# The last chunk of a gated recurrence: its own row buffer, its own logits bank, and a router that is moved up

## Chip, cores and metric

The kernel runs as one program on 1 core of a Trainium2 chip. The metric is the device time of one execution in microseconds (us). Five engines work side by side: TensorE (PE in the profile, its weight loads PEld), VectorE (DVE), ScalarE (ACT), GpSimd (POOL) and SyncE (SP, which here only issues DMAs). Each engine has its own instruction stream, in order; streams are tied together by semaphores that are counted up and waited for.

## The reference

One model layer over 8 x 1024 tokens of width 128: a long-convolution mixer, a mixture of 16 experts, a gated recurrence, and the same 16 experts again, each with a layer norm in front and a residual. The change lies where the recurrence ends and routes its rows to the second expert stage:

```
z = sigmoid(x_in @ Wz + bz);  h_tilde = x_in @ Wh + bh
a, b = 1 - z, z * h_tilde
h[t] = a[t] * h[t-1] + b[t]                  # along the sequence
x = x + (silu(x_n @ W2 + b2) + h) @ Wo + bo  # the new rows
# then, as the front of the expert stage:
score = softmax(layernorm(x) @ Wg + bg)      # 16 experts
gate, idx = max(score), argmax(score)
pos = running count of earlier tokens with the same expert; kept if pos < 512
```

A kept row goes to slot 512 * idx + pos of a table in HBM, from which the experts read.

## The kernel before

The recurrent stage (`build_recurrent`) cuts the 8192 tokens into NC = 16 chunks of 512 (four tiles of 128 tokens) and runs them as a software pipeline: every engine has its own `step(c, par)`, par being the parity of the chunk, two steps at each end are written out (four on SyncE, VectorE and GpSimd), the middle ones are a hardware loop. Inside a step the 512 channels of the recurrence are four blocks m = 0 to 3.

In the order of the data, for chunk c and block m: TensorE forms the z gate (into bank pZ) and the h candidate (pH); ScalarE takes the tanh of z and makes a and z; VectorE forms b (`gate`, L2000) and runs the recurrence (`scan`, L2008); GpSimd adds the skip path (`total`, L1756, into SF); ScalarE and VectorE split the sum into a rounded part and a rest (`high_sum` L1911, `low_sum` L1986); TensorE multiplies by Wo (`down`, L1795, into pY). When all four blocks are in, ScalarE adds the bias (`output`, L1915), TensorE transposes back (`transpose_out`, L1837), and VectorE adds the residual rows (`new_rows`, L1991). The residual is in the buffer R, where SyncE has put it (`residual`, L1702); SyncE later stores the new rows (`store`, L1712).

Behind that stands the router of the chunk (class `Router`): `dve_norm` (layer norm of the new rows), `pe_transpose` (L242), `act_transposed` (L261), `pe_logits` (L248, bank pS), `dve_onehot` (L270 to L278), `act_tanh` (L283), `pe_counts` (L290 and L293, bank pS), `dve_slots` (L305 to L316: gate value and slot numbers) and `pool_send` (L329: four indirect DMAs by GpSimd, 128 rows each, from R to the slot table). Router of chunk c - 2 is spread over step c.

Three things tie the end of the stage together. R has two buffers, by parity: the residual rows of chunk 15 go where those of chunk 13 were, so SyncE waits until chunk 13's rows are stored and its four sends are done. All logits and counts share one bank, pS, so the order in the streams keeps them apart. And the stage ends with a barrier of all engines, behind which SyncE loads the experts' rows from the slot table (`e_rows`, L1328); GpSimd reaches the barrier only when every send is done. Before the barrier SyncE also issues the first four weight loads of the experts (L1273 and L1274, 256 KB each), after the residual of chunk 15 in its stream.

In this document a step and its chunk are named as total(15, 3): chunk 15, block 3.

Of the kernel before, what the change touches and what calls it, by code (L numbers as in the profile page):

```python
# [184 lines left out]
class Router:  # L185
# [3 lines left out]
    def __init__(self, nc, ctx, n, bufs, R, w, slots, tables, pT, pL, pC, scalar_norm):  # L189
# [6 lines left out]
        self.pL = pL[:, 0:n * NE].rearrange("p (j e) -> p j e", e=NE)  # L196
        self.pC = pC[:, 128:128 + n * NE]
        self.pD = pC[:, 256:256 + NE]
# [11 lines left out]
        self.sent = [sem(f"r_sent{k}") for k in range(bufs)]  # L210

    STEPS2 = 5
    STEPS3 = 8

# [30 lines left out]
    def pe_logits(self, pe, r):  # L245
        pe.wait_ge(self.xt, r + 1)
        for j in range(self.n):
            last = pe.matmul(self.pL[:, j, :], self.XNT[:, P * j:P * j + P], self.w["gate"][:], start=True, stop=True)  # L248
        last.then_inc(self.lg_ps, 1)
# [13 lines left out]
    def dve_onehot(self, dve, r):  # L263
# [21 lines left out]
    def pe_counts(self, pe, r):  # L285

        pe.wait_ge(self.onehot, r + 1)
        n, oh, t = self.n, self.oh, self.t
        for k in range(n):
            pe.matmul(self.pC[:, NE * k:], t["tri16"][:] if k == 0 else t["ones16"][:], oh[:, 0:NE * (n - k)],  # L290
                      start=k == 0, stop=k == n - 1)
        for k in range(n):
            last = pe.matmul(self.pD, t["ones16"][:], oh[:, NE * k:NE * k + NE], start=k == 0, stop=k == n - 1)  # L293
        last.then_inc(self.count_ps, 1)

    def dve_slots(self, dve, r, par):
# [4 lines left out]
        q, over = lg[:, 2], lg[:, 3]  # L301
        dve.wait_ge(self.exped, r + 1)
        dve.wait_ge(self.count_ps, r + 1)

# [5 lines left out]
        ch.link(nc.vector.tensor_tensor(q, self.pC.rearrange("p (j e) -> p j e", e=NE), wide(self.base[:]), ALU.add))  # L310
        ch.step(nc.vector.tensor_tensor(self.base[:], self.base[:], self.pD, ALU.add))
# [12 lines left out]
    def pool_send(self, pool, r, par, tiles=None):  # L324
# [1294 lines left out]
def build_recurrent(nc, weights, x, by_token, out, slots, keep, loads):  # L1619
# [8 lines left out]
    with ExitStack() as ctx:  # L1628
# [10 lines left out]
        R = sb("rows", [P, 2, CT, ROW])  # L1639
# [10 lines left out]
        rt = Router(nc, ctx, CT, 2, R, keep["gatew"], slots, keep["tables"], pX, pS, pS, False)  # L1650
# [27 lines left out]

        def first(c):
# [8 lines left out]
        def _(sp):  # L1688
# [9 lines left out]
            def residual(c, par):  # L1698
# [3 lines left out]
                sp.dma_start(R[:, par, :, 0:D], one(xin, c)).then_inc(r_landed[par], 16)  # L1702
# [31 lines left out]
        def _(pool):  # L1734
# [23 lines left out]
            def step(c, par):  # L1758
# [26 lines left out]
            for c in range(NC - 3, NC):  # L1785
                rt.pool_send(pool, c, c % 2, range(CT))
# [4 lines left out]
        def _(pe):  # L1791
# [48 lines left out]
            def step(c, par):  # L1840
                for m in range(EC):
# [13 lines left out]
                    if exists(c - 2):  # L1855
# [4 lines left out]
                        elif m == 1:  # L1860
                            pe.wait_ge(sl, EC * c)
                            rt.pe_logits(pe, c - 2)
                        elif m == 3:
# [4 lines left out]
                    gate_block(c, par, m, WH, pH[m % 2], h_ps)  # L1868
                    if m == 1 and exists(c - 1):
# [21 lines left out]
        def _(act):  # L1891
# [25 lines left out]
            def step(c, par):  # L1917
                for m in range(EC):
# [16 lines left out]
                    if m == 2 and exists(c - 2):  # L1935
# [146 lines left out]
```

## Time and profile before

| | us |
|---|---|
| three runs | 1169.9, 1171.9, 1172.62 |
| median | 1171.9 |
| profiled execution, its own time | 1168.58 |
| its span, first to last instruction | 1166.8 |
| around the span | 1.78 |
| TensorE busy | 988.1 (85% of the span) |
| VectorE busy | 912.8 (78%) |
| mean granted TensorE clock | 0.919 |

The span is that of one execution under the profiler. Busy shares are means over stages with different limits: in the recurrent stage's middle TensorE is busy all the time, at its end and between the stages hardly at all. The granted clock is a share of the full 2.4 GHz; its other level is 1.2 GHz, 0.50.

### The profile page before, as it was taken

How to read it: one execution, taken by the hardware profiler on the slowest of the kernel's cores; microseconds unless marked ns; L12 is line 12 of the kernel's file. 1: busy time of each engine (PE TensorE's matmuls, PEld its weight loads, DVE VectorE, ACT ScalarE, POOL GpSimd, SP SyncE). 2: the span in 40 equal slices, each digit the busy share in tenths (PEclk: the TensorE clock that was granted, in tenths of full speed). 3: DMA queues.
4: the chain of work that ended last, by engine and by line, in shares of the span. 5: the costliest groups of instructions: out<-in, count | busy, mean ns of one | idle time of the engine just before them, and what ended most of it. 6: DMA issues, size and time to landing. Idle time of an engine off the chain costs nothing. (4 is left out here: it accounts for less than half of the span.)

```text
span 1166.8 us, 21208 instructions
## 1 busy us (share of the span) xinstructions
PE 988.1 (85%) x6702; PEld 822.7 (71%) x6702; DVE 912.8 (78%) x2512; ACT 687.7 (59%) x1190; POOL 409.1 (35%) x374
## 2 busy tenths in 40 slices
PE   3999686687259992999999999999999999349995
PEld 2889686676247771788888888888888888237773
DVE  5887889588359995757888888888888977649994
ACT  1655662377259993665555565555555564139993
POOL 1323200057700003232434445444344333314767
PEclk9999888788579997899999999999999999669997
DMA  5569998632153343101011111101111100252231
GB/s 140 114 150 205 164 186 153 194 115 93 47 195 101 117 135 134 41 17 28 15 41 43 43 45 43 39 14 38 38 38 41 34 22 22 68 179 84 89 100 38
DMA packets 120045, 99.20 MB, mean 85 GB/s; under 512 B 8677, under 2 KB 104869, under 8 KB 119992
## 3 DMA queue, kind: packets, MB, share of 16 engines
q1 hardware_dynamic: 110572, 84.65, 28.5%
q0 software_dynamic: 8192, 12.71, 3.8%
q10 hardware_dynamic: 1228, 1.19, 0.3%
q8 instruction: 26, 0.43, 0.2%
q14 instruction: 27, 0.22, 0.1%
HBM read 64.20 MB, written 38.67 MB: 88 GB/s over the span
## 5 line engine op out<-in xcount | busy, mean ns | idle before, releaser
L1756 POOL TENSOR_TENSOR b_sf<-b_h,b_sk 128x512 f32<-128x512 f32 x64 | 88.0, 1375 | 244.1 <-DVE b_h L2008 244.1
L1795 PE MATMUL b_pH<-b_xih,b_Wh_high 128*128 128x512 f32 x256 | 103.8, 406 | 0.0
L1506 DVE TENSOR_TENSOR e_htl<-e_hf,e_hth 128x512 fp32r<-128x512 f32 x128 | 86.1, 688 | 19.9 <-ACT e_hth L1455 19.8
L1795 PE MATMUL b_pH<-b_xih,b_Wh_low 128*128 128x512 f32 x256 | 100.3, 392 | 0.0
L1795 PE MATMUL b_pZ<-b_xih,b_Wz_high 128*128 128x512 f32 x256 | 100.0, 391 | 0.0
L1795 PE MATMUL b_pZ<-b_xih,b_Wz_low 128*128 128x512 f32 x256 | 99.8, 390 | 0.0
L1795 PE MATMUL b_pH<-b_xil,b_Wh_high 128*128 128x512 f32 x256 | 99.8, 390 | 0.0
L1795 PE MATMUL b_pZ<-b_xil,b_Wz_high 128*128 128x512 f32 x256 | 99.6, 389 | 0.0
L1454 ACT ACTIVATE e_hf<-e_pH,cols 128x512 f32<-128x512 f32 x128 | 93.4, 730 | 6.4 <-PE e_pH L1384 6.2
L1370 POOL DMA_INDIRECT out<-e_o,e_token x64 | 74.9, 1171 | 60.0 <-DVE e_o L1517 43.8
L1924 ACT ACTIVATE b_z<-b_pZ,b_bz 128x512 f32<-128x512 f32 x64 | 44.2, 691 | 85.1 <-PE b_pZ L1795 78.2
L1455 ACT ACTIVATE e_hth<-e_pH,cols 128x512 fp32r<-128x512 f32 x128 | 93.9, 734 | 0.0
L1911 ACT ACTIVATE b_sh<-b_sf 128x512 fp32r<-128x512 f32 x64 | 40.1, 626 | 88.6 <-POOL b_sf L1756 88.1
L329 POOL DMA_INDIRECT slots<-b_rows,r_idx x64 | 71.7, 1120 | 52.9 <-DVE r_idx L316 37.8
L1743 POOL DMA_INDIRECT b_xb<-x,place x32 | 35.3, 1103 | 154.5 <-issue 131.4
L409 POOL DMA_INDIRECT slots<-o_rows,place x64 | 62.9, 982 | 50.6 <-DVE place L614 31.0
L851 PE MATMUL pV<-W,XNT 128*128 128x256 f32 x576 | 78.1, 285 | 0.0
L1193 PE MATMUL pY<-VG,toep 128*128 128x64 f16 (+4 forms) x1920 | 58.3, 192 | 23.1 <-issue 11.5
L1193 PEld LDWEIGHTS pY<-VG,toep 128*128 128x128 f16 x1920 | 57.7, 102 | 24.1 <-ACT VG L1209 12.0
L851 PEld LDWEIGHTS pV<-W,XNT 128*128 128x128 f32 x576 | 74.3, 193 | 0.2
L1986 DVE TENSOR_TENSOR b_sl<-b_sf,b_sh 128x512 fp32r<-128x512 f32 x64 | 43.9, 686 | 34.2 <-ACT b_sh L1911 33.1
L1904 ACT ACTIVATE b_xf<-b_pU,cols 128x512 f32<-128x512 f32 x64 | 43.6, 682 | 33.4 <-PE b_pU L1795 33.3
(307 smaller groups left out, 2888.8 us busy)
## 6 DMA issues: line engine op xcount, KB each, us to landing
toep<-filt_rows SPq DMA_DIRECT2D x8, 1408.0 KB, 13.8
slots<-empty SPq DMA_DIRECT2D x8, 1056.0 KB, 14.1
w1f<-in_L_ffn_W SPq DMA_DIRECT2D x32, 256.0 KB, 2.9
w2f<-in_L_ffn_W SPq DMA_DIRECT2D x32, 256.0 KB, 2.8
e_rows<-slots SPq DMA_DIRECT2D x2, 3696.0 KB, 14.0
toep<-filt_rows SPq DMA_DIRECT2D x8, 736.0 KB, 9.9
U<-in_L_attn_a_u SPq DMA_DIRECT2D x8, 512.0 KB, 4.3
o_rows<-in_L_attn_a_u SPq DMA_DIRECT2D x8, 512.0 KB, 4.8
```

The costliest lines, as they stand in the source:

```text
L329: pool.indirect_dma_start(out=self.slots, out_offset=bass.IndirectOffsetOnAxis(ap=self.idx[:, par, j:j + 1], axis=0), in_=self.R[:, par, j ...
L409: pool.indirect_dma_start(out=slots, out_offset=bass.IndirectOffsetOnAxis(ap=idx[:, N * b + j:N * b + j + 1], axis=0), in_=R[:, N * b + j, ...
L851: last = pe.matmul(to, XNT[:, b % 2, xp, P * j + k:P * j + k + P], W[:, wp, D + TC * k:D + TC * k + TC], start=False, stop=k == 2 and (xp, ...
L1193: last = pe.matmul(pY[r][:, c, B * d:], slots[r][:, c, k, x0 - P * d:x0 - P * d + P], VG[:, r, v, c, 0:B * (TB - d)], start=d == 0 and (k, ...
L1370: pool.indirect_dma_start(out=out, out_offset=bass.IndirectOffsetOnAxis(ap=token[:, par, j:j + 1], axis=0), in_=O[:, par, j, :], in_offset ...
L1454: act.activation(HF[:, k, :], pH[k % 2][:], ACT.Relu, bias=bias)
L1455: act.activation(HT[0][:, par, k, :], pH[k % 2][:], ACT.Relu, bias=bias).then_inc(h_high, 1)
L1506: nc.vector.tensor_tensor(HT[1][:, par, k, :], HF[:, k, :], f32(HT[0][:, par, k, :]), ALU.subtract).then_inc(h_low, 1)
L1756: pool.tensor_tensor(SF[:, m, :], H[:, par, m, :], SK[:, par, m, :], ALU.add).then_inc(s_done, 1)
L1795: last = pe.matmul(dst, w[i], x[j], start=start and n == 0, stop=stop and n == len(PARTS) - 1)
L1924: act.activation(Z[:, m, :], pZ[:], ACT.Tanh, scale=0.5, bias=bz2[:, m:m + 1]).then_inc(z_read, 1)
L1986: nc.vector.tensor_tensor(S[1][:, m, :], SF[:, m, :], f32(S[0][:, m, :]), ALU.subtract).then_inc(sl, 1)
```

## The change

The residual of chunk 15 gets a third buffer of R (`row_buffer`), so SyncE issues it without the waits on chunk 13's store and sends; the four weight loads that stand behind it in SyncE's stream come forward with it. The sends of chunk 15 still count on the semaphore of the odd chunks. The logits and counts of chunk 15 go to bank pZ (`late`), all others stay in pS (`bank`). The last sum of the recurrence, total(15, 3), moves from GpSimd to VectorE. In the last step, 15, the router of chunk 13 is moved: its logits stand ahead of z(15, 1) and not of h(15, 1), its one-hot behind scan(15, 0) and not scan(15, 1), its counts ahead of the transposes of chunk 14, its slots behind scan(15, 2) and not scan(15, 3); the new rows of chunk 14 stand behind scan(15, 1). In the tail, the logits of chunk 14 stand ahead of the last quarter of down(15), `output(15)` ahead of tanh(14), and new_rows(15) ahead of slots(14). In every chunk `dve_slots` now waits for the counts only where they are read, and for the one-hot at its head.

```diff
-    def __init__(self, nc, ctx, n, bufs, R, w, slots, tables, pT, pL, pC, scalar_norm):
+    def __init__(self, nc, ctx, n, bufs, R, w, slots, tables, pT, pL, scalar_norm, last, late):
...
+    def sums(self, r):
+        bank = self.late if isinstance(r, int) and r == self.last else self.bank
+        return (bank[:, 0:self.n * NE].rearrange("p (j e) -> p j e", e=NE), bank[:, 128:128 + self.n * NE],
+                bank[:, 256:256 + NE])
...
         dve.wait_ge(self.exped, r + 1)
-        dve.wait_ge(self.count_ps, r + 1)
-
+        dve.wait_ge(self.onehot, r + 1)
         ch.link(nc.vector.tensor_scalar(q, lg[:, 1], -1.0, 1.0, ALU.mult, ALU.add))
...
         nc.vector.reciprocal(self.R[:, par, :, C_GATE], self.sm[:, 6, :])
-        ch.link(nc.vector.tensor_tensor(q, self.pC.rearrange("p (j e) -> p j e", e=NE), wide(self.base[:]), ALU.add))
+        dve.wait_ge(self.count_ps, r + 1)
+        ch.link(nc.vector.tensor_tensor(q, pC.rearrange("p (j e) -> p j e", e=NE), wide(self.base[:]), ALU.add))
...
-        R = sb("rows", [P, 2, CT, ROW])
+        R = sb("rows", [P, 3, CT, ROW])
...
+        def row_buffer(c, par):
+            return 2 if isinstance(c, int) and c == NC - 1 else par
...
                 if exists(c - 2):
-                    sp.wait_ge(stored[par], turn(c, par))
-                    sp.nop(nofuse=True)
-                    sp.wait_ge(rt.sent[par], CT * turn(c, par))
+                    if row_buffer(c, par) == par:
+                        sp.wait_ge(stored[par], turn(c, par))
+                        sp.nop(nofuse=True)
+                        sp.wait_ge(rt.sent[par], CT * turn(c, par))
                     residual(c, par)
...
-                    total(c, par, m)
+                    if not (isinstance(c, int) and c == NC - 1 and m == EC - 1):
+                        total(c, par, m)
...
                     gate_block(c, par, m, WH, pH[m % 2], h_ps)
+                    if last(c) and m == 0:
+                        pe.wait_ge(rt.done, NC - 3)
+                        rt.pe_logits(pe, c - 2)
+                    elif last(c) and m == 1:
+                        rt.pe_counts(pe, c - 2)
...
             down(NC - 1, range(EC - 1))
+            pe.wait_ge(rt.done, NC - 2)
+            rt.pe_logits(pe, NC - 2)
             down(NC - 1, [EC - 1])
-            rt.pe_logits(pe, NC - 2)
             rt.pe_counts(pe, NC - 2)
+            pe.wait_ge(rt.xt, NC - 1)
             transpose_out(NC - 1)
             rt.pe_transpose(pe, NC - 1)
+            pe.wait_ge(z_read, EC * NC + 1)
             rt.pe_logits(pe, NC - 1)
...
+            output(NC - 1)
             rt.act_tanh(act, NC - 2)
-            output(NC - 1)
...
+                    if last(c):
+                        if m == 0:
+                            rt.dve_onehot(dve, c - 2)
+                        elif m == 1:
+                            new_rows(c - 1, 1 - par)
+                        else:
+                            rt.dve_slots(dve, c - 2, par)
 
                 gate(c, EC - 1)
+                if last(c):
+                    scan(c, par, EC - 1)
+                    dve.wait_ge(scan_done, EC * NC + EC)
+                    dve.wait_ge(s_done, EC * NC - 1)
+                    nc.vector.tensor_tensor(SF[:, EC - 1, :], H[:, par, EC - 1, :], SK[:, par, EC - 1, :], ALU.add
+                                            ).then_inc(s_done, 1)
+                    low_sum(c, EC - 2)
+                    low_sum(c, EC - 1)
+                    return
...
-            low_sum(NC - 1, EC - 1)
             rt.dve_onehot(dve, NC - 2)
+            new_rows(NC - 1, 1)
             rt.dve_slots(dve, NC - 2, 0)
-            new_rows(NC - 1, 1)
             rt.dve_onehot(dve, NC - 1)
-            rt.dve_slots(dve, NC - 1, 1)
+            rt.dve_slots(dve, NC - 1, row_buffer(NC - 1, 1))
```

VectorE at the end of step 15, before. L1986 is `low_sum`, L2000 `gate`, L2008 `scan`; from L305 on it is slots(13).

```order
L1986 TENSOR_TENSOR b_sl<-b_sf,b_sh 128x512 [waits b_sh]
L2000 SCALAR_TENSOR_TENSOR b_bb<-b_pH,cols,b_z 128x512 [waits b_a_ready,b_h_ps]
L2008 SCALAR_TENSOR_TENSOR b_h<-b_a,b_h,b_bb 128x512 [waits b_scan_done,b_b_done]
L2000 SCALAR_TENSOR_TENSOR b_bb<-b_pH,cols,b_z 128x512 [waits b_a_ready,b_h_ps]
L1986 TENSOR_TENSOR b_sl<-b_sf,b_sh 128x512 [waits b_sh]
L2008 SCALAR_TENSOR_TENSOR b_h<-b_a,b_h,b_bb 128x512 [waits b_scan_done,b_b_done]
L305 TENSOR_SCALAR r_lg<-r_lg 128x64 [waits r_count_ps_4,r_exped_4]
L306 RECIPROCAL r_lg<-r_lg 128x64 [waits r_small_4]
```

The same place in the changed kernel. L324 is the last instruction of slots(13), L2027 `gate`, L2035 `scan`, L2073 the moved sum, L2012 `low_sum`, L276 the head of onehot(14).

```order
L323 TENSOR_TENSOR r_lg<-r_lg,r_oh 128x64 [waits r_small_4]
L324 TENSOR_REDUCE r_idx<-r_lg 128x4 [waits r_small_4]
L2027 SCALAR_TENSOR_TENSOR b_bb<-b_pH,cols,b_z 128x512 [waits b_a_ready,b_h_ps]
L2035 SCALAR_TENSOR_TENSOR b_h<-b_a,b_h,b_bb 128x512 [waits b_scan_done,b_b_done]
L2073 TENSOR_TENSOR b_sf<-b_h,b_sk 128x512 [waits b_s_done,b_scan_done]
L2012 TENSOR_TENSOR b_sl<-b_sf,b_sh 128x512 [waits b_sh] x2
L276 TENSOR_TENSOR r_lg<-b_pS,gate_b 128x64 [waits r_lg_ps_4]
L277 TENSOR_REDUCE r_sm<-r_lg 128x4 [waits r_small_4]
```

Slots(13) went ahead of the last gate and scan; the last sum came in behind that scan, and both last `low_sum` follow it.

TensorE in the tail, before. Three L1795 rows are one quarter of down(15); L248 is the logits and L290 the head of the counts of chunk 14.

```order
L1795 MATMUL b_pY<-b_sh,b_Wo_low 128x512
L1795 MATMUL b_pY<-b_sh,b_Wo_high 128x512 [waits b_sl,b_sh]
L1795 MATMUL b_pY<-b_sl,b_Wo_high 128x512
L1795 MATMUL b_pY<-b_sh,b_Wo_low 128x512
L248 MATMUL b_pS<-gate_w,r_xnt 128x16 [waits r_xt_4]
L248 MATMUL b_pS<-gate_w,r_xnt 128x16 x3
L290 MATMUL b_pS<-r_oh,t_tri 128x64 [waits r_onehot_4]
```

The same place in the changed kernel (L1813 `down`, L253 logits, L297 counts).

```order
L1813 MATMUL b_pY<-b_sh,b_Wo_low 128x512
L253 MATMUL b_pS<-gate_w,r_xnt 128x16 [waits r_xt_4,r_done_4]
L253 MATMUL b_pS<-gate_w,r_xnt 128x16 x3
L1813 MATMUL b_pY<-b_sh,b_Wo_high 128x512 [waits b_sl,b_sh]
L1813 MATMUL b_pY<-b_sl,b_Wo_high 128x512
L1813 MATMUL b_pY<-b_sh,b_Wo_low 128x512
L297 MATMUL b_pS<-r_oh,t_tri 128x64 [waits r_onehot_4]
```

The logits of chunk 14 stand between the third and the last quarter of down(15).

SyncE from the store of chunk 12 on, before. L1712 is `store`, L1702 `residual`, L1273 and L1274 the weight loads.

```order
L1712 DMA out<-b_rows 128x4x128 [waits b_rows_ready]
L1702 DMA b_rows<-by_token 128x4x128 [waits b_stored0,r_sent0_4,b_r_landed0]
L1712 DMA out<-b_rows 128x4x128 [waits b_rows_ready]
L1702 DMA b_rows<-by_token 128x4x128 [waits b_stored1,r_sent1_4,b_r_landed1]
L1273 DMA w1f<-in_L_ffn_W 128x512
L1274 DMA w2f<-in_L_ffn_W 128x4x128
```

And in the changed kernel (L1728 `store`, L1718 `residual`, L1281 and L1282 the weight loads).

```order
L1728 DMA out<-b_rows 128x4x128 [waits b_rows_ready]
L1718 DMA b_rows<-by_token 128x4x128 [waits b_stored0,r_sent0_4,b_r_landed0]
L1728 DMA out<-b_rows 128x4x128 [waits b_rows_ready]
L1718 DMA b_rows<-by_token 128x4x128 [waits b_r_landed1]
L1281 DMA w1f<-in_L_ffn_W 128x512
L1282 DMA w2f<-in_L_ffn_W 128x4x128
```

Only the waits of the second `residual`, that of chunk 15, have changed: the store and the sends of chunk 13 are gone from them. That of chunk 14 keeps its own.

## Rows read from the trace of the kernel before

**Rows 1.** The chain of waits, its first long piece: start us, us, what.
```profile
1032.08 2.74 DMA e_rows<-slots
```

**Rows 2.** Timeline of SyncE: start us, us to issue, engine, line, DMA.
```profile
981.12 0.38 SPq L1702 DMA_DIRECT2D b_rows<-by_token  x1
...
1007.16 0.38 SPq L1702 DMA_DIRECT2D b_rows<-by_token  x1
1007.58 1.25 SPq L1273 DMA_DIRECT2D w1f<-in_L_ffn_W  x1
...
1032.08 0.34 SPq L1328 DMA_DIRECT2D e_rows<-slots  x1
```

**Rows 3.** Timeline of GpSimd: start us, us, instruction, idle time before it and its releaser.
```profile
997.22 1.26 POOL L1756 TENSOR_TENSOR b_sf<-b_h,b_sk 128x512 f32<-128x512 f32 x1 [2.66 <-DVE b_h L2008]
...
1004.86 1.03 POOL L329 DMA_INDIRECT slots<-b_rows,r_idx  x1 [0.30 <-issue]
1009.89 0.97 POOL L329 DMA_INDIRECT slots<-b_rows,r_idx  x1 [4.01 <-DVE r_idx L316]
...
1013.72 0.97 POOL L329 DMA_INDIRECT slots<-b_rows,r_idx  x1 [0.30 <-issue]
1025.36 0.97 POOL L329 DMA_INDIRECT slots<-b_rows,r_idx  x1 [10.67 <-DVE r_idx L316]
```

**Rows 4.** Timeline of VectorE, columns as in rows 3.
```profile
984.69 0.68 DVE L1991 TENSOR_TENSOR b_rows<-b_pX,b_rows 128x512 f32<-128x512 f32 x1
...
990.54 0.68 DVE L1986 TENSOR_TENSOR b_sl<-b_sf,b_sh 128x512 fp32r<-128x512 f32 x1
991.14 0.74 DVE L2000 SCALAR_TENSOR_TENSOR b_bb<-b_pH,cols,b_z 128x512 f32<-128x512 f32 x1
...
993.12 0.73 DVE L2000 SCALAR_TENSOR_TENSOR b_bb<-b_pH,cols,b_z 128x512 f32<-128x512 f32 x1
...
997.05 0.17 DVE L305 TENSOR_SCALAR r_lg<-r_lg 128x64 f32<-128x64 f32 x1
...
1000.16 0.68 DVE L1986 TENSOR_TENSOR b_sl<-b_sf,b_sh 128x512 fp32r<-128x512 f32 x1
...
1010.12 0.69 DVE L1991 TENSOR_TENSOR b_rows<-b_pX,b_rows 128x512 f32<-128x512 f32 x1 [0.99 <-DMA b_rows<-by_token]
...
1021.06 0.22 DVE L278 TENSOR_TENSOR r_oh<-r_lg,r_sm 128x64 bf16<-128x64 f32 x1
1021.87 0.20 DVE L305 TENSOR_SCALAR r_lg<-r_lg 128x64 f32<-128x64 f32 x1 [0.58 <-PE b_pS L293]
...
1024.38 0.22 DVE L316 TENSOR_REDUCE r_idx<-r_lg 128x4 int32<-128x64 f32 x1
```

**Rows 5.** Timeline of TensorE, columns as in rows 3.
```profile
1000.99 0.77 PE L1795 MATMUL b_pY<-b_sh,b_Wo_high 128*128 128x512 f32 x1 [3.97 <-DVE b_sl L1986]
...
1002.41 1.72 PE L248 MATMUL b_pS<-gate_w,r_xnt 128*128 128x16 f32 x8
...
1006.14 1.09 PE L1837 MATMUL b_pX<-ident,b_yt 128*128 128x128 f32 x4
```

**Rows 6.** Timeline of ScalarE, columns as in rows 3.
```profile
1005.10 0.67 ACT L1915 ACTIVATE b_yt<-b_pY,cols 128x512 f32<-128x512 f32 x1
```

**Rows 7.** Stretches: length, busy us per engine, granted TensorE clock, DMA share, GB/s.
```profile
994.00:997.00 3.00, 0.91 (x3) 0.48 (x3) 1.75 (x2) 1.11 (x2) 0.55 (x1) 1.00 0.00 0
...
1001.00:1004.00 3.00, 3.00 (x11) 2.71 (x11) 0.00 (x0) 0.00 (x0) 2.38 (x3) 0.50 0.04 10
...
1008.00:1016.00 8.00, 0.09 (x1) 0.09 (x2) 6.33 (x35) 0.00 (x0) 3.88 (x4) 0.50 0.83 238
```

**Rows 8.** DMA issues of 940 to 1035 us: KB each, median us to landing.
```profile
b_rows<-by_token SPq DMA_DIRECT2D x3, 256.0 KB, 3.1
```

**Rows 9.** Instructions on tile b_rows: ns min/median/max; last line: landing of its DMAs.
```profile
L329 POOL DMA_INDIRECT slots<-b_rows,r_idx x64: 970/982/1597, 579.1 to 1029.2; - x64
...
DMA to landing us min/median/max: 2.1/2.6/5.4
```

More of the change, by code:

```diff
@@ L195, in __init__ @@
         self.pT = pT
-        self.pL = pL[:, 0:n * NE].rearrange("p (j e) -> p j e", e=NE)
-        self.pC = pC[:, 128:128 + n * NE]
-        self.pD = pC[:, 256:256 + NE]
+        self.last, self.bank, self.late = last, pL, late
         self.XN = sb("r_xn", [P, n, D])
@@ L246, in pe_logits @@
         pe.wait_ge(self.xt, r + 1)
+        pL, _, _ = self.sums(r)
         for j in range(self.n):
-            last = pe.matmul(self.pL[:, j, :], self.XNT[:, P * j:P * j + P], self.w["gate"][:], start=True, stop=True)
+            last = pe.matmul(pL[:, j, :], self.XNT[:, P * j:P * j + P], self.w["gate"][:], start=True, stop=True)
         last.then_inc(self.lg_ps, 1)
@@ L288, in pe_counts @@
         n, oh, t = self.n, self.oh, self.t
+        _, pC, pD = self.sums(r)
         for k in range(n):
-            pe.matmul(self.pC[:, NE * k:], t["tri16"][:] if k == 0 else t["ones16"][:], oh[:, 0:NE * (n - k)],
+            pe.matmul(pC[:, NE * k:], t["tri16"][:] if k == 0 else t["ones16"][:], oh[:, 0:NE * (n - k)],
                       start=k == 0, stop=k == n - 1)
         for k in range(n):
-            last = pe.matmul(self.pD, t["ones16"][:], oh[:, NE * k:NE * k + NE], start=k == 0, stop=k == n - 1)
+            last = pe.matmul(pD, t["ones16"][:], oh[:, NE * k:NE * k + NE], start=k == 0, stop=k == n - 1)
         last.then_inc(self.count_ps, 1)
@@ L1677, in placed, with last @@
             return 16 * (c - par + 3)
+        def row_buffer(c, par):
+            return 2 if isinstance(c, int) and c == NC - 1 else par
+        def last(c):
+            return isinstance(c, int) and c == NC - 1
         def first(c):
@@ L1859, in step @@
                             rt.pe_transpose(pe, c - 2)
-                        elif m == 1:
+                        elif m == 1 and not last(c):
                             pe.wait_ge(sl, EC * c)
                             rt.pe_logits(pe, c - 2)
-                        elif m == 3:
+                        elif m == 3 and not last(c):
                             rt.pe_counts(pe, c - 2)
@@ L1934, in step @@
                         high_sum(c - 1, EC - 1)
-                    if m == 2 and exists(c - 2):
+                    if m == (1 if last(c) else 2) and exists(c - 2):
                         rt.act_tanh(act, c - 2)
@@ L2014, in step @@
                 for m in range(EC - 1):
-                    if m == 2 and exists(c - 1):
+                    if m == 2 and exists(c - 1) and not last(c):
                         new_rows(c - 1, 1 - par)
@@ L2030, in step @@
                             low_x(c + 1, 1 - par, 2)
-                        if exists(c - 2):
+                        if exists(c - 2) and not last(c):
                             rt.dve_onehot(dve, c - 2)
-                gate(c, EC - 1)
+                    if last(c):
[5 more added lines that the diff above has]
+                            rt.dve_slots(dve, c - 2, par)
+                gate(c, EC - 1)
+                if last(c):
[7 more added lines that the diff above has]
+                    return
                 low_sum(c, EC - 2)
```

23 lines of the change are left out of this document (13 added, 10 removed).

## The prediction

> **What bounds the kernel now.** I read the chain of waits first, for where the change can reach the end of the kernel at all. Its first long piece is the load of the experts' rows from the slot table [rows 1], and SyncE issues that load at 1032.08, right behind the barrier [rows 2]. So whatever lets the recurrent stage end earlier moves everything behind the barrier forward by as much; the expert stage takes nothing else from here. Then the engines' timelines, backward from the barrier. GpSimd's last four sends, those of chunk 15, start at 1025.36 [rows 3], 0.76 behind the last instruction of slots(15) on VectorE, which ends at 1024.60 [rows 4]. Slots(15) hangs on the new rows of chunk 15, at 1010.12, by a chain in which one engine waits for the next: 14.48 us from new_rows(15) to the end of slots(15). And new_rows(15) waited 0.99 for the DMA of its residual [rows 4]. SyncE issued that DMA only at 1007.16 [rows 2], because it waits for the four sends of chunk 13, the last of which GpSimd issued at 1004.86 for 1.03 us [rows 3]. The stretches show the engines mostly idle here, with TensorE's granted clock down from 1.00 (2.4 GHz) to 0.50 (1.2 GHz) from 1001 on, after TensorE had done nothing from 997 to 1001 [rows 5, 7]. No engine is the bound; a row of waits is.
>
> **The change, part by part.** All times are those of the profiled execution. I ask when new_rows(15) can start, and what it costs from there.
>
> The residual of chunk 15 goes out right behind that of chunk 14, issued at 981.12 [rows 2], so it is there some 20 us before it is wanted: this wait goes. What is late next is the sum chain of chunk 15 itself, which I rebuild from where VectorE's order changes.
>
> New_rows(14) comes forward past onehot(13) and now waits for its own residual, which keeps the wait on chunk 12's sends: issued at 981.12, 3.1 to landing [rows 8], so 984.22 instead of 984.69 [rows 4]. Queued behind it on VectorE is the whole of step 15. The landing has gone from 2.1 to 5.4 [rows 9], so the ends are 983.2 and 986.5; I take the median of this end of the stage, as the row of the same DMA.
>
> From 984.22: new_rows and norm 5.85 (984.69 to 990.54) to 990.07; low_sum, gate and scan of block 2, 2.58 (990.54 to 993.12) to 992.65; slots(13), now here, 3.11 (997.05 to 1000.16; GpSimd's sum runs beside its start as it did before) to 995.76; the last gate and scan 1.98 (991.14 to 993.12) to 997.74 [rows 4]. The moved sum is an operation that VectorE has not done: its nearest row is low_sum, same shape, two operands from SBUF, 0.68 [rows 4]; GpSimd's took 1.26 [rows 3]. I take 0.68 plus 0.1 until the scan is seen as done, as the shape is the same, and keep 0.4 to 1.3 as its ends: 998.52. Low_sum of block 2 is queued behind it: 0.68, to 999.20, and TensorE starts 0.15 later (1000.84 to 1000.99) [rows 4, 5], at 999.35. That is the price of the move: before, this part of down(15) was done by 997 [rows 7]. The last low_sum and its ScalarE half run under TensorE's work.
>
> TensorE: a quarter of down(15) 1.42 (1000.99 to 1002.41), the logits of chunk 14 1.72, another quarter 1.42: 1003.91; transposes 1.09 [rows 5]; ScalarE's output between them 0.67 [rows 6]; three hand-offs of 0.15 as above: new_rows(15) starts at 1006.1. I take the rows at the lower clock: before, TensorE did 0.91 us of work in 994 to 997, the third quarter of down(15), nothing until 1000.99, and then stood at 0.50; now that quarter too waits until 999.35, so TensorE is idle for longer. Output(15) ahead of tanh(14) saves what the order held back before: the sum was complete about when the logits began, 1002.41 [rows 5], and output began at 1005.10 [rows 6]. Onehot(14) and counts(14) lie beside the last quarter and output; if that cover is gone they cost some tenths.
>
> So new_rows(15) goes from 1010.12 to about 1006.1: 4.0 us. The rest of the chain is the same instructions, with one wait less: L305 no longer waits for the counts, 0.58 idle [rows 4]; it can follow L278 (end 1021.28) instead of starting at 1021.87: 0.55. Slots(14) now stands behind new_rows(15) and lies under the transposes and logits of chunk 15, which need VectorE late: the last of onehot(15)'s seven short instructions starts 10.94 behind new_rows(15) (1010.12 to 1021.06), its first, at 0.25 each (an estimate from 0.22 and a hand-off), about 9.4. Norm and slots(14) fill 5.85 + 2.73 (1021.87 to 1024.60) = 8.6 of it [rows 4]. Chunk 15 in pZ is what allows this: nobody has to have read pS. The earlier count wait in the other fifteen chunks changes nothing, since TensorE is the bound there. The moved logits, one-hot and counts of chunk 13 change places within the same sum on TensorE, and VectorE has waits there to put them in.
>
> GpSimd is the check on this sum. Slots(14) ends at 1006.1 + 8.6 = 1014.7, its sends start 0.76 later, and four take 4.80 (1009.89 to 1013.72 plus 0.97), with 0.30 to the next [rows 3]: free at 1020.6. Slots(15) ends at 1024.60 - 4.55 = 1020.05, sends due at 1020.8. So GpSimd is just free, with 0.2 in hand.
>
> Sum: 4.0 + 0.55 = 4.55, say 4.6 us earlier, to 1164.0 on the profiled execution (1168.58). That execution lies 3.3 below the median of the three runs, 1171.9; the forecast stands on the median: 1171.9 - 4.6 = 1167.3. With the ends of the residual (gain 1.0 more, 2.3 less), of the sum (0.4 more, 0.5 less) and of the hand-offs (nothing or double, 0.45 either way) all on one side the gain is 1.3 to 6.5, 1165.4 to 1170.6: this is the forecast's own range.
>
> **The rivals.**
>
> *GpSimd's sends become the bound.* The sends of chunks 14 and 15 now follow one another, and those of chunk 14 run beside onehot(15) and slots(15). If VectorE holds them up, each taking the longest seen, 1.597, instead of 0.97 [rows 9], the last ones end 4 x 0.63 - 0.2 = 2.3 later: gain 2.3, 1169.6. For it: the margin of 0.2. Against: before, the sends of chunk 14 ran beside the whole norm of chunk 15 and still came every 1.28 [rows 3, 4]. The Trainium skill, "SBUF — State Buffer", section "SBUF: two separate sides", says that descriptors of DMAs issued by GpSimd cannot be written while VectorE runs an instruction in a two-port mode; by that the delay would be real here, as the 1.597 row suggests; the sends beside the norm of chunk 15 don't show it.
>
> *The clock stays up.* If TensorE is still granted 1.00 at 999.35, its 5.65 us of work up to new_rows(15) take about half: gain 4.6 + 2.8 = 7.4, 1164.5, less what GpSimd then withholds, nothing, since both chains start from new_rows(15). Against it stands the row of 0.50 after a shorter idle time.
>
> *The loads in front (slower).* SyncE now issues the residual of chunk 15 and four weight loads (1 MB) within two us or so of the residual of chunk 14, on which VectorE's whole step waits. If they share the 16 DMA engines evenly with it, 0.25 + 0.25 (store) + 0.25 + 1.0 = 1.75 MB at the 238 GB/s of the stretch with those loads [rows 7] are 7.4 us behind the 2.1 of the fastest landing [rows 9]: 990.6, 6.4 later than in my sum, and the kernel is 1.8 slower: 1173.7. It decides from a landing 7.7 us behind the issue on. Against: before, the same loads followed the residual of chunk 15 by 0.42 us, and it was read 2.96 us behind its issue [rows 2, 4].
>
> *The change doesn't reach the end.* If some wait that I don't see (the new ones of TensorE on slots and transposes, say) puts new_rows(15) back to 1010.1, the 0.55 remains: 1171.4.
>
> **How the numbers follow.** Chances: forecast 0.70, clock up 0.06, GpSimd's sends 0.09, not reaching the end 0.08, slower 0.07. What a measurement can tell here from no change is 0.2%, 2.3 us. Faster by more: nearly all of the first (0.68), the clock 0.06, half of the sends, 0.05: 0.79. Slower by more: the larger part of the slower case, whose price of 1.8 lies just under the bound, and its like: 0.05. Within: the rest, 0.16. The range goes from the clock case, 1164.5, less some run-to-run spread, to just past the sends' case: 1163.8 to 1170.2.
>
> **What would show it.** In the trace after: new_rows(15) without idle time for a DMA, at 1005 to 1007, and waiting on transposes; new_rows(14) held by the landing of its residual, near 984; SyncE's weight loads at about 983; slots(14) finished before the logits of chunk 15; the eight last sends of GpSimd in one row with under 1 us between the two fours; the load of the experts' rows at about 1027.5. I am wrong if new_rows(14) starts after 987, if new_rows(15) starts after 1008, or if GpSimd reaches the last sends late.

## Result and the profile after

| | before | after |
|---|---|---|
| median, us | 1170.61 (7 runs, 1169.23 to 1172.62) | 1165.63 (7 runs, 1162.89 to 1169.85) |
| profiled execution, its own time | 1168.58 | 1162.89 |
| its span | 1166.8 | 1161.1 |
| mean granted TensorE clock | 0.919 | 0.927 |

The ratio after to before is 0.9962, 95% interval 0.9949 to 0.9976, so the changed kernel is 2.8 to 6.0 us faster. The forecast, 1167.3, is 1.7 above the median measured.

The two profiled executions differ by 5.7 us in span, but not all of that is the change. I measure the **tail**: from the start of the low half of step 14's last sum on VectorE (low_sum(14, 3), the first instruction of step 15) to the issue of the load of the experts' rows. Before, it runs from 970.88 to 1032.08, 61.20 us; after, from 969.30 to 1026.01, 56.71 us: 4.49 less. The rest of the 5.7 is a start of the tail that comes 1.58 earlier, less an expert stage that took 0.37 longer. At the recurrence's first scan after was 2.40 ahead (485.77 before, 483.37 after), in front of anything that the change touches, and it lost 0.82 of that up to the tail. To set a time of after beside one of before in this tail, add 1.58. Two lines of before that stand in no group of rows, where its tail starts (VectorE) and its last send (GpSimd):

```profile
970.88 0.68 DVE L1986 TENSOR_TENSOR b_sl<-b_sf,b_sh 128x512 fp32r<-128x512 f32 x1
```

```profile
1029.19 0.97 POOL L329 DMA_INDIRECT slots<-b_rows,r_idx  x1 [0.30 <-issue]
```

The chain of waits of after, its first long piece (start us, us, what), which answers to [rows 1]:

```profile
1026.01 3.14 DMA e_rows<-slots
```

SyncE's timeline after, which answers to [rows 2]:

```profile
979.51 0.38 SPq L1718 DMA_DIRECT2D b_rows<-by_token  x1
979.95 0.50 SPq L1728 DMA_DIRECT2D out<-b_rows  x1
980.55 0.45 SPq L1718 DMA_DIRECT2D b_rows<-by_token  x1
981.04 0.69 SPq L1281 DMA_DIRECT2D w1f<-in_L_ffn_W  x1
...
1026.01 0.34 SPq L1336 DMA_DIRECT2D e_rows<-slots  x1
```

The residual of chunk 15 (the second b_rows) follows that of chunk 14 by 1.04, and the four weight loads follow it. The residuals of this end of the stage, which answer to [rows 8], now take 3.3 to landing.

```profile
b_rows<-by_token SPq DMA_DIRECT2D x3, 256.0 KB, 3.3
```

VectorE's timeline after, in which the rows answer to [rows 4] (columns as there):

```profile
969.30 0.68 DVE L2012 TENSOR_TENSOR b_sl<-b_sf,b_sh 128x512 fp32r<-128x512 f32 x1
...
982.89 0.69 DVE L2018 TENSOR_TENSOR b_rows<-b_pX,b_rows 128x512 f32<-128x512 f32 x1 [1.90 <-DMA b_rows<-by_token]
...
988.75 0.69 DVE L2012 TENSOR_TENSOR b_sl<-b_sf,b_sh 128x512 fp32r<-128x512 f32 x1
...
991.33 0.17 DVE L312 TENSOR_SCALAR r_lg<-r_lg 128x64 f32<-128x64 f32 x1
...
994.46 0.74 DVE L2027 SCALAR_TENSOR_TENSOR b_bb<-b_pH,cols,b_z 128x512 f32<-128x512 f32 x1
995.23 1.33 DVE L2035 TENSOR_TENSOR_SCAN b_h<-b_a,b_h,b_bb 128x512 f32<-128x512 f32 x1
996.59 0.72 DVE L2073 TENSOR_TENSOR b_sf<-b_h,b_sk 128x512 f32<-128x512 f32 x1
997.24 1.46 DVE L2012 TENSOR_TENSOR b_sl<-b_sf,b_sh 128x512 fp32r<-128x512 f32 x2
...
1004.62 0.69 DVE L2018 TENSOR_TENSOR b_rows<-b_pX,b_rows 128x512 f32<-128x512 f32 x1 [1.73 <-PE b_pX L1855]
...
1010.47 0.19 DVE L312 TENSOR_SCALAR r_lg<-r_lg 128x64 f32<-128x64 f32 x1
...
1014.19 0.23 DVE L276 TENSOR_TENSOR r_lg<-b_pZ,gate_b 128x64 f32<-128x64 f32 x1 [0.99 <-PE b_pZ L253]
...
1015.95 0.28 DVE L312 TENSOR_SCALAR r_lg<-r_lg 128x64 f32<-128x64 f32 x1
...
1018.60 0.22 DVE L324 TENSOR_REDUCE r_idx<-r_lg 128x4 int32<-128x64 f32 x1
```

Read it from the bottom. New_rows(15), at 1004.62, no longer waits for a DMA but 1.73 for TensorE's transposes. Behind it stand the norm, then slots(14) from 1010.47; VectorE is through with those 0.99 before the logits of chunk 15 reach it, so slots(14) costs nothing where it is now. Above, the last sum of the recurrence (L2073, 0.72) stands between the last scan and the two low halves.

TensorE after, for [rows 5], and ScalarE's output, for [rows 6]:

```profile
998.06 0.77 PE L1813 MATMUL b_pY<-b_sh,b_Wo_high 128*128 128x512 f32 x1 [5.95 <-ACT b_sh L1937]
...
999.48 1.72 PE L253 MATMUL b_pS<-gate_w,r_xnt 128*128 128x16 f32 x8
1001.04 0.77 PE L1813 MATMUL b_pY<-b_sh,b_Wo_high 128*128 128x512 f32 x1
...
1003.49 1.09 PE L1855 MATMUL b_pX<-ident,b_yt 128*128 128x128 f32 x4
```

```profile
1002.71 0.69 ACT L1941 ACTIVATE b_yt<-b_pY,cols 128x512 f32<-128x512 f32 x1 [4.73 <-PE b_pY L1813]
```

The third quarter of down(15) comes after 5.95 in which TensorE was idle, and its first product takes 0.77, as that of the last quarter did before. The stretches, for [rows 7]:

```profile
994.00:996.00 2.00, 0.00 (x0) 0.00 (x0) 1.90 (x5) 0.00 (x0) 0.70 (x1) 0.98 0.00 0
996.00:998.00 2.00, 0.00 (x0) 0.00 (x0) 1.88 (x3) 0.63 (x1) 1.39 (x3) 0.50 0.03 7
998.00:1002.00 4.00, 3.94 (x13) 3.53 (x14) 1.38 (x5) 0.00 (x0) 1.82 (x2) 0.50 0.06 15
```

The granted clock falls to 0.50 (1.2 GHz) at about 996, while TensorE has nothing to do, and stays there. GpSimd's sends after, for [rows 3]:

```profile
1013.96 0.97 POOL L337 DMA_INDIRECT slots<-b_rows,r_idx  x1 [13.84 <-DVE r_idx L324]
...
1017.79 0.97 POOL L337 DMA_INDIRECT slots<-b_rows,r_idx  x1 [0.30 <-issue]
1019.58 0.97 POOL L337 DMA_INDIRECT slots<-b_rows,r_idx  x1 [0.82 <-DVE r_idx L324]
...
1023.41 0.97 POOL L337 DMA_INDIRECT slots<-b_rows,r_idx  x1 [0.30 <-issue]
```

The last two fours now follow each other with 0.82 between them where 0.30 is the gap when nothing is waited for: GpSimd had 0.52 in hand, and VectorE still sets the end.

### The profile page after: what moved, and what is told of

Read it like the earlier page. It is cut to its first block and busy times, and to the rows that moved or that the text cites. A ratio compares the mean times of both kernels' runs of the same rounds, so it can differ in the third digit from the quotient of the medians.

```text
span 1161.1 us, 21203 instructions
## 1 busy us (share of the span) xinstructions
PE 980.8 (84%) x6695; PEld 818.1 (70%) x6702; DVE 915.3 (79%) x2513; ACT 687.7 (59%) x1190; POOL 406.8 (35%) x373
## 5 line engine op out<-in xcount | busy, mean ns | idle before, releaser
L1813 PE MATMUL b_pH<-b_xih,b_Wh_high 128*128 128x512 f32 x256 | 103.6, 405 | 0.0
L1813 PE MATMUL b_pH<-b_xih,b_Wh_low 128*128 128x512 f32 x256 | 100.1, 391 | 0.0
L1813 PE MATMUL b_pZ<-b_xih,b_Wz_high 128*128 128x512 f32 x256 | 100.0, 391 | 0.0
L1813 PE MATMUL b_pZ<-b_xih,b_Wz_low 128*128 128x512 f32 x256 | 99.7, 390 | 0.0
L1813 PE MATMUL b_pH<-b_xil,b_Wh_high 128*128 128x512 f32 x256 | 99.6, 389 | 0.0
L1813 PE MATMUL b_pZ<-b_xil,b_Wz_high 128*128 128x512 f32 x256 | 99.6, 389 | 0.0
L2012 DVE TENSOR_TENSOR b_sl<-b_sf,b_sh 128x512 fp32r<-128x512 f32 x64 | 43.9, 686 | 30.7 <-ACT b_sh L1937 29.5
```

What stands on the lines that cost most here:

```text
L1813: last = pe.matmul(dst, w[i], x[j], start=start and n == 0, stop=stop and n == len(PARTS) - 1)
```

## Experiments

Theory: the order on VectorE, and what TensorE gets from it, sets the end; each part of the change is worth what it takes off the chain from low_sum to the last onehot. Rival: the buffer, and with it the residual that no longer comes late, is the gain. All tails are measured as above; the table splits each at new_rows(15). One execution was profiled of each.

| kernel | tail starts | e_rows issued | tail | to new_rows(15) | from there |
|---|---|---|---|---|---|
| before | 970.88 | 1032.08 | 61.20 | 39.24 | 21.96 |
| e1, buffer only | 973.63 | 1033.79 | 60.16 | 38.15 | 22.01 |
| after | 969.30 | 1026.01 | 56.71 | 35.32 | 21.39 |
| e2, two buffers | 970.67 | 1027.27 | 56.60 | 35.19 | 21.41 |
| e3, sum on GpSimd | 970.37 | 1026.49 | 56.12 | 34.42 | 21.70 |
| e6, one bank | 971.58 | 1029.17 | 57.59 | 35.28 | 22.31 |
| e7, count wait first | 972.24 | 1029.26 | 57.02 | 35.29 | 21.73 |
| e8, slots(14) first | 972.84 | 1030.99 | 58.15 | 36.87 | 21.28 |
| e5, slots(13) late | 971.58 | 1025.17 | 53.59 | 32.19 | 21.40 |
| e9, tight | 973.92 | 1026.75 | 52.83 | 31.18 | 21.65 |

The tail is what to compare. The first scan of the recurrence starts at 483.37 to 488.49 in these ten executions, and from the issue of e_rows to the end it takes 134.7 to 137.4, with the same instructions in both places: single times differ by several us for reasons outside of what the kernels change. Where kernels have the same instructions in the same order, the pieces of the tail agree closely: 35.19 to 35.32 up to new_rows(15) in after, e2, e6 and e7, and 21.39 to 21.41 from there in after, e2 and e5. A difference of one or two tenths between two tails says nothing by itself.

**e1: the kernel before, with the third buffer and nothing else.**

```diff
-        R = sb("rows", [P, 2, CT, ROW])
+        R = sb("rows", [P, 3, CT, ROW])
...
+                    if row_buffer(c, par) == par:
...
```

> Measure: the tail, from low_sum(14, 3) on VectorE at the head of step 15 to the issue of the load of the experts' rows. Kernel before: 970.88 to 1032.08, 61.20 us; changed kernel: 969.30 to 1026.01, 56.71 us. This run is the kernel before with the third row buffer alone, all orders as before. My theory (the gain is that new_rows(15) stands ahead of slots(14) and that slots(13) has left the end of the sum chain; the residual's wait alone was worth what new_rows(15) waited for it, 0.99): new_rows(15) directly behind slots(14), tail 60.2. Rival (the wait for the residual held the end, the rest is small): tail 56.7 to 57.5.

Measured: tail 60.16, single time 1170.45. The DMA wait is gone, and the kernel gains 1.04, not 4.5. VectorE's timeline of e1:

```profile
1011.65 0.22 DVE L316 TENSOR_REDUCE r_idx<-r_lg 128x4 int32<-128x64 f32 x1
1011.78 0.68 DVE L1997 TENSOR_TENSOR b_rows<-b_pX,b_rows 128x512 f32<-128x512 f32 x1
```

New_rows(15) now stands right behind the last instruction of slots(14), without a wait: VectorE's own queue is what comes next. The rival falls: the buffer alone is not the gain.

**e2: the kernel after, with two buffers.**

```diff
-            return 2 if isinstance(c, int) and c == NC - 1 else par
+            return par
```

> The changed kernel with two row buffers as before; every other part of the change stands. My theory: slots(13) is done 5.7 us earlier than before, so chunk 13's sends end early too (last issued at 999.15 in the changed kernel's trace, 2.1 to landing), the residual of chunk 15 is issued at about 1001.4 on that scale, and with 3.1 to 3.3 to landing it is there at 1004.5 to 1004.7, just when new_rows(15) starts (1004.62): tail 56.7 to 57.0 against 56.71. Rival (the third buffer is what the gain needs): new_rows(15) waits as long as before, tail 58 or more.

Measured: tail 56.60, time 1165.56. The residual of chunk 15 goes out only at 1002.64 again, and that is early enough. SyncE's and VectorE's timelines of e2:

```profile
1002.64 0.38 SPq L1718 DMA_DIRECT2D b_rows<-by_token  x1
```

```profile
1005.86 0.69 DVE L2018 TENSOR_TENSOR b_rows<-b_pX,b_rows 128x512 f32<-128x512 f32 x1 [1.73 <-PE b_pX L1855]
```

What ends the wait of new_rows(15) is TensorE, as with three buffers. The sends of chunk 13, which held this DMA, have themselves come forward with slots(13): they start at 996.54 here. In the new order the third buffer buys nothing that can be measured here. The one thing it might have cost, the loads in front of the residual of chunk 14, can be read from the time between the issue of that residual and new_rows(14): 3.38 after, and 3.22 here (980.89 to 984.11), where nothing follows it so closely.

**e3: the kernel after, with the last sum on GpSimd as before.**

```diff
-                    if not (isinstance(c, int) and c == NC - 1 and m == EC - 1):
-                        total(c, par, m)
+                    total(c, par, m)
...
-                    nc.vector.tensor_tensor(SF[:, EC - 1, :], H[:, par, EC - 1, :], SK[:, par, EC - 1, :], ALU.add
-                                            ).then_inc(s_done, 1)
```

> The changed kernel with total(15, 3) back on GpSimd; the order on VectorE is otherwise that of the changed kernel. My theory: the moved sum stands in front of low_sum(15, 2), for which TensorE waits, and costs its 0.72 there; the logits of chunk 14 cover what GpSimd's 1.27 makes low_sum(15, 3) later: down(15) 0.7 earlier, tail 56.0. Rival (the sum is faster on VectorE, 0.72 against 1.27, and lies on the path): tail 57.2 or more.

Measured: tail 56.12, time 1164.11. VectorE's timeline of e3:

```profile
997.42 0.67 DVE L2011 TENSOR_TENSOR b_sl<-b_sf,b_sh 128x512 fp32r<-128x512 f32 x1
999.92 0.69 DVE L2011 TENSOR_TENSOR b_sl<-b_sf,b_sh 128x512 fp32r<-128x512 f32 x1 [1.83 <-ACT b_sh L1936]
```

The low half of block 2 starts 27.05 into the tail and not 27.94, so the third quarter and the logits start 0.9 earlier on TensorE; the last low half waits 1.83 for the slower sum, under that work. The move of the sum, by itself, costs 0.59. That is the sum of two parts: up to new_rows(15) the move costs 0.90 (35.32 against 34.42), and behind the last send it gives 0.31 back, since with the sum on GpSimd the load of the experts' rows follows that send by 2.91, as before, and not by 2.60. GpSimd's and SyncE's timelines of e3:

```profile
1023.58 0.97 POOL L337 DMA_INDIRECT slots<-b_rows,r_idx  x1 [0.30 <-issue]
```

```profile
1026.49 0.34 SPq L1336 DMA_DIRECT2D e_rows<-slots  x1
```

**e6: the kernel after, with the logits of chunk 15 in the common bank.**

```diff
-        bank = self.late if isinstance(r, int) and r == self.last else self.bank
+        bank = self.bank
...
-            pe.wait_ge(z_read, EC * NC + 1)
+            pe.wait_ge(rt.done, NC - 1)
```

> The kernel after, with one part undone: the logits and counts of the last chunk go into the bank that the other chunks use (pS), so its logits on TensorE wait until VectorE has read the counts of chunk 14. Tail: from the start of the low half of step 14's last sum to the issue of the e_rows load; 56.71 us in the kernel after. Theory (VectorE's order sets the tail, and each part counts by what it puts ahead of VectorE's last onehot): in the kernel after, slots(14) runs while TensorE, ScalarE and TensorE again make the logits of chunk 15, and ends 0.99 us before they arrive; with one bank the logits start only at the end of that read, about 1 us later than now, so the tail is 57.5 to 57.9 us. Rival (the second bank is worth nothing, since the order alone hides slots(14)): 56.6 to 56.8 us.

Measured: tail 57.59, time 1166.05. VectorE's timeline of e6, the first instruction of onehot(15):

```profile
1017.43 0.23 DVE L276 TENSOR_TENSOR r_lg<-b_pS,gate_b 128x64 f32<-128x64 f32 x1 [1.98 <-PE b_pS L253]
```

It waits 1.98 for TensorE, not 0.99, as TensorE's logits of chunk 15 waited 1.73 for VectorE's slots(14), which read the counts. The second bank is worth 0.88.

**e7: the kernel after, with the count wait ahead of the gate arithmetic.**

```diff
-        dve.wait_ge(self.onehot, r + 1)
+        dve.wait_ge(self.count_ps, r + 1)
         ch.link(nc.vector.tensor_scalar(q, lg[:, 1], -1.0, 1.0, ALU.mult, ALU.add))
...
-        dve.wait_ge(self.count_ps, r + 1)
         ch.link(nc.vector.tensor_tensor(q, pC.rearrange("p (j e) -> p j e", e=NE), wide(self.base[:]), ALU.add))
```

> The kernel after, with one part undone: the wait for the counts stands again at the head of the slots, ahead of the gate arithmetic (five instructions, about 1.4 us), in every step. Tail as before defined (low half of step 14's last sum to the issue of e_rows), 56.71 us in the kernel after. Theory: only slots(15) at the end has its counts late, by some 0.5 us that the five instructions now hide, so the tail is 57.1 to 57.4 us. Rival (the wait is met anyway): 56.6 to 56.8. A second reading from the same run: from the first scan of step 0 to the same low half takes 485.93 us in the kernel after and 485.11 in the one before; if the moved wait is what costs the loop 0.8 us, it is near 485.1 here, else it stays near 485.9.

Measured: tail 57.02, time 1166.84: 0.31 more, less than the theory's 0.4 to 0.7 and more than the rival's nothing. VectorE's timeline of e7, the first of slots(15) and the last:

```profile
1019.34 0.20 DVE L312 TENSOR_SCALAR r_lg<-r_lg 128x64 f32<-128x64 f32 x1 [0.59 <-PE b_pZ L300]
...
1021.85 0.22 DVE L323 TENSOR_REDUCE r_idx<-r_lg 128x4 int32<-128x64 f32 x1
```

The wait of 0.59 is back. But slots(15) then takes 2.73 (1019.34 to 1022.07), and in the kernel after 2.87 (1015.95 to 1018.82): what the earlier start gains is in part lost again, some instructions being drawn out (L312 0.28 and not 0.20). As for the second reading of the expectation, the stretch from the first scan to the tail takes 485.39 here. With the wait where it was it takes 485.11 to 485.57 (before, e1, e7), with the moved wait 485.43 to 486.45 (after and the six others). Kernels that do the same there differ by up to 1.0, so this doesn't settle it: the moved wait may cost the fifteen other chunks some tenths together, and that stays open.

**e8: the kernel after, with slots(14) ahead of new_rows(15).**

```diff
-            new_rows(NC - 1, 1)
             rt.dve_slots(dve, NC - 2, 0)
+            new_rows(NC - 1, 1)
```

> The kernel after, with the order of two calls on VectorE put back: the slots of chunk 14 (2.75 us) ahead of the new rows of chunk 15. Tail as before defined, 56.71 us in the kernel after. Theory: new_rows(15) waits now 1.7 us for the transposes behind onehot(14); slots(14) uses that gap and pushes new_rows(15) by about 1.0 us plus what the counts of chunk 14 make it wait, and behind it the stretch in which VectorE waits for the logits of chunk 15 lies empty: tail 57.8 to 58.6 us. Rival (where slots(14) stands makes no difference, since the gap of 1.7 us ahead of new_rows(15) takes it in): 56.5 to 57.0 us.

Measured: tail 58.15, time 1168.91. VectorE's timeline of e8:

```profile
1009.71 0.68 DVE L2018 TENSOR_TENSOR b_rows<-b_pX,b_rows 128x512 f32<-128x512 f32 x1
...
1019.32 0.23 DVE L276 TENSOR_TENSOR r_lg<-b_pZ,gate_b 128x64 f32<-128x64 f32 x1 [3.64 <-PE b_pZ L253]
```

New_rows(15) comes 1.55 later in the tail, and the 3.64 for which VectorE waits ahead of onehot(15), as it did before, lie empty. This one exchange is worth 1.44, more than any other part undone.

**e5: slots(13) behind the last low half, the banks exchanged** (chunk 14 in pZ, chunk 15 in pS), so that the logits of chunk 14 need not wait for slots(13). TensorE's waits in front of the two logits change places with the banks.

```diff
-                        else:
-                            rt.dve_slots(dve, c - 2, par)
...
                     low_sum(c, EC - 2)
                     low_sum(c, EC - 1)
+                    rt.dve_slots(dve, c - 2, par)
...
-        rt = Router(nc, ctx, CT, 3, R, keep["gatew"], slots, keep["tables"], pX, pS, False, NC - 1, pZ)
+        rt = Router(nc, ctx, CT, 3, R, keep["gatew"], slots, keep["tables"], pX, pS, False, NC - 2, pZ)
```

> The changed kernel with the two late banks exchanged (logits and counts of chunk 14 in pZ, of chunk 15 in pS), so that the logits of chunk 14 need not wait for slots(13), and slots(13) put behind low_sum(15, 3) instead of ahead of the last gate. My theory (slots(13), 3.1 us, stands on the path to down(15) in the changed kernel): the third quarter of down(15) starts 3 us earlier, onehot(14) then stands behind slots(13) and the counts and transposes behind that, new_rows(15) 3 us earlier, tail 53.7. Rival (TensorE's clock and the handing from engine to engine set the pace, or GpSimd's sends bind next): tail 56 to 57.

Measured: tail 53.59, time 1164.41. The 3.13 of slots(13) leave the path to down(15), whose third quarter starts 25.90 into the tail and not 28.76. TensorE's timeline of e5, the third quarter and the counts of chunk 14:

```profile
997.48 0.47 PE L1813 MATMUL b_pY<-b_sh,b_Wo_high 128*128 128x512 f32 x1 [3.06 <-ACT b_sh L1937]
...
1002.37 0.24 PE L297 MATMUL b_pZ<-r_oh,t_tri 128*128 128x64 bf16 x1 [1.43 <-DVE r_oh L284]
```

That is 2.86 earlier and not 3.13: the last scan now takes 1.76, where it took 1.33 after, and runs beside GpSimd's sum of block 2, which starts at 993.65 and takes 1.28. Slots(13) also stays on another path, as the expectation had it: TensorE's counts, and the transposes behind them, wait 1.43 for onehot(14), which now stands behind slots(13) on VectorE. VectorE's timeline of e5, the last scan:

```profile
994.25 1.76 DVE L2035 TENSOR_TENSOR_SCAN b_h<-b_a,b_h,b_bb 128x512 f32<-128x512 f32 x1
```

**e9: e5, with the low half of block 2 ahead of the last sum, and the transposes of chunk 15 ahead of the counts of chunk 14.**

```diff
+                    low_sum(c, EC - 2)
                     dve.wait_ge(scan_done, EC * NC + EC)
...
-                    low_sum(c, EC - 2)
                     low_sum(c, EC - 1)
                     rt.dve_slots(dve, c - 2, par)
...
-            rt.pe_counts(pe, NC - 2)
             pe.wait_ge(rt.xt, NC - 1)
             transpose_out(NC - 1)
+            rt.pe_counts(pe, NC - 2)
```

> A version that is meant to be faster than both: the kernel with exchanged banks and the slots of chunk 13 behind the last low half (tail 53.59 us), and on top of it the low half of the third quarter ahead of the last sum on VectorE, so that the third product and the logits start about 0.5 us earlier, and the transposes of chunk 15 ahead of the counts of chunk 14 on TensorE (0.9 us). Tail as before defined. Theory: new_rows(15) comes at the end of onehot(14) or of the transposes, whichever is later, 1.2 to 1.5 us earlier than at 53.59: tail 52.0 to 52.5 us, time 1162.3 to 1163.3. Rival (GpSimd's sends set the end by now, three times four with 1.28 us between): not under 53.3 us, and the last sends then start 0.3 us behind the ones ahead with no wait for VectorE.

Measured: median 1160.79 (6 runs, 1159.51 to 1163.43) against 1169.79 of the kernel before (11 runs, 1166.40 to 1172.82); ratio 0.9923, interval 0.9904 to 0.9942. It is the fastest kernel here. The tail is 52.83: 0.76 less than in e5 and not 1.1 to 1.6, a miss for the theory. The rival misses too: the tail is under its 53.3, and GpSimd's last sends still wait 0.82 for VectorE. VectorE's timeline of e9:

```profile
1000.30 0.69 DVE L2012 TENSOR_TENSOR b_sl<-b_sf,b_sh 128x512 fp32r<-128x512 f32 x1 [0.70 <-ACT b_sh L1937]
...
1005.10 0.68 DVE L2018 TENSOR_TENSOR b_rows<-b_pX,b_rows 128x512 f32<-128x512 f32 x1
...
1007.54 0.40 DVE L117 TENSOR_SCALAR r_sm<-r_sm 128x4 int32<-128x4 int32 x1
```

New_rows(15) comes with no wait, right behind onehot(14): VectorE is the bound of this piece. I had left out the 0.70 for which the last low half waits for ScalarE's high half, now that no other low half stands in that gap; and 0.23 go to one instruction, L117 of the norm, which takes 0.17 after.

## Why the prediction was right, and where not

**The path to new_rows(15).** The forecast was 1006.1, and 1004.62 + 1.58 = 1006.20 was measured. Step by step: new_rows(14) was forecast at 984.22 and came at 984.47, since the residual took 3.38 from issue to use and not 3.1. From there to the third quarter 15.13 was forecast and 15.17 measured; within it the last gate and scan took 2.13 and not 1.98 (the scan 1.33, beside GpSimd's sends of chunk 13 now), and the moved sum 0.65 and not 0.78. On TensorE and ScalarE 6.75 was forecast and 6.56 measured: the logits' group shows 1.72, but the next product started 1.56 behind it, as matmuls overlap.

**What made these 3.92 us.** Here the prediction named too simple a cause. It took the residual's wait as gone because of the buffer; e1 and e2 show that the buffer alone brings 1.04, and that in the new order the wait is gone without it. The traces split the 3.92 thus: the low half for which TensorE's last stretch waits starts 1.34 earlier in the tail (29.28 before, at 1000.16 [rows 4]; 27.94 after). From its start to new_rows(15) it takes 9.96 before, 8.98 in e8, where new_rows(15) stands behind slots(14) too but has its residual, and 7.38 after, with slots(14) behind. The three parts are 1.34, 0.98 and 1.60; the 8.98 is close to e1's 8.88, where the buffer alone was added to the old order. That slots(14) lies free where it is now, beside the transposes and logits of chunk 15, and that this needs the second bank, the prediction had, and e8 (1.44) and e6 (0.88) bear it out. That the moved sum stands on the path it had as well, as a price; e3 shows that the price need not have been paid. That the earlier count wait changes nothing in the fifteen other chunks is not shown: after lost 0.82 on the way to the tail, and e7 leaves open whether any of it is that wait's.

**The step that missed: 0.55 from the count wait.** From new_rows(15) to the end of slots(15) it took 14.48 before and 14.20 after, a gain of 0.28. The wait ahead of slots(15) went, from 0.81 between the starts of the last onehot instruction and the first of slots (1021.06 to 1021.87 [rows 4]) to 0.33 (1015.62 to 1015.95), but slots(15) became 0.14 longer, and the last instruction of onehot(15) came 0.06 later behind new_rows(15). e7 prices the whole edit at 0.31. That the sum, 4.55, came so near to 4.49 is luck: the missing 0.27 was made up by 0.29 from a place of which the prediction said nothing. From the last send to the load of the experts' rows it took 2.89 before (1029.19 to 1032.08) and 2.60 after (1023.41 to 1026.01); e3 shows that this goes with the moved sum, which the prediction had counted as a price alone.

**GpSimd.** The forecast was 0.2 in hand, and 0.52 was measured; nearly all of the difference is that slots(15) ended 0.27 later behind new_rows(15) than reckoned (14.20, not 13.93).

**The time.** Of the 1.7 by which 1165.63 lies under the forecast, 1.3 are the base: three runs had a median of 1171.9, seven have 1170.61. The gains, 4.98 measured and 4.6 forecast, can't be told apart with an interval of 2.8 to 6.0.

**The rivals.** Sends that VectorE holds up: those of chunk 14, beside onehot(15) and slots(15), came every 1.28, as before, so this rival did not happen. The Trainium skill, "SBUF — State Buffer", section "SBUF: two separate sides", has GpSimd's descriptors wait for VectorE's two-port instructions; the trace doesn't show that for these small ones. The loads in front cost 0.16 at most, by e2. The clock did not stay up: it was 0.50 from 996 on, but see below. And the change did reach the end: the load of the experts' rows came 4.49 earlier in the tail.

## What to carry over

Where a row of waits sets the end of a stage, rebuild every in-order queue from the point where the change first touches it, and ask of each call what the engine would otherwise do at that time: work belongs where its engine waits anyway, which was worth more here (1.44 in e8) than taking away the transfer wait that the profile named (1.04 in e1). Undo each part alone: in the new order one part of this change did nothing (the buffer), and one cost 0.6 us (the sum). Compare short stretches between two fixed instructions, when single executions differ by more outside of them than the change is worth.

## What the runs showed of the chip

**The clock stays up across a shorter idle time.** In the kernel after, TensorE had nothing to do from about 992 to 998.06 (5.95 idle), and the granted clock was 0.50 when work came back. In e9 it is idle for 2.41 at this place. TensorE's timeline of e9, the third quarter:

```profile
999.14 0.47 PE L1813 MATMUL b_pY<-b_sh,b_Wo_high 128*128 128x512 f32 x1 [2.41 <-DVE b_sl L2012]
```

Stretches of e9, columns as in [rows 7]:

```profile
997.00:999.00 2.00, 0.00 (x0) 0.00 (x0) 2.00 (x3) 1.11 (x2) 0.34 (x1) 1.00 0.00 0
999.00:1001.00 2.00, 1.73 (x11) 1.53 (x11) 1.30 (x3) 0.63 (x1) 0.00 (x0) 1.00 0.00 0
```

The clock is 1.00 (2.4 GHz) through the third quarter and the logits, and a product of down takes 0.47 where it took 0.77; the stretch 1002 to 1004 is the first at 0.50. In e5, with 3.06 idle, the third quarter's first product takes 0.47 too, but the clock is 0.50 in the stretch 999 to 1001, in the midst of TensorE's work. So the rival that I gave 0.06 comes true in part where the third quarter starts earlier: 25.22 into the tail in e9, 28.76 after.

**One instruction of VectorE can wait long for GpSimd.** The same L314 of slots, which has two inputs in SBUF, takes 0.23 in slots(14) and 0.73 in slots(13), where GpSimd's sum runs from 991.50 for 1.27; L278 of onehot(13) takes 1.80 and not 0.23, where GpSimd's sum runs from 974.53 for 1.30. VectorE's timeline after:

```profile
974.13 1.80 DVE L278 TENSOR_TENSOR r_lg<-r_lg,r_sm 128x64 f32<-128x64 f32 x1
...
992.12 0.73 DVE L314 SCALAR_TENSOR_TENSOR r_lg<-r_lg 128x64 f32<-128x64 f32 x1
```

Both end some 0.1 behind the end of GpSimd's sum (975.83 and 992.77). The Trainium skill, "SBUF — State Buffer", section "SBUF: two separate sides", says that a VectorE instruction with two inputs in SBUF and a GpSimd instruction that reads SBUF lock each other out: whichever starts first holds the port for its whole instruction, and the other waits. The row of L314 agrees. L278 is on record as started 0.40 ahead of GpSimd's sum, and waited all the same; a send of 1.56 was still running then (972.96 to 974.52), and whether that send held it for those 0.40 no row shows. The last scan of e5, above, is another case (1.76 and not 1.33). In the other direction, GpSimd's last sum in e3 starts 0.17 behind a low half on VectorE and takes 1.64, where the one ahead of it takes 1.27.

**The end behind the sends.** From the last send to the issue of e_rows it takes 2.89 to 2.91 in the three kernels whose last sum is on GpSimd (before, e1, e3) and 2.60 or 2.61 in the seven others. As e3 differs from after in that sum alone, the 0.31 goes with it; by what way is open.
